# Rescheduling the start, the quarter boundaries and the hand-over between halves of a fused Mamba and mixture-of-experts layer

**Profiler page.** The page is one execution under the profiler, slowest core; times in us unless marked ns, Lnnn a source line. Parts: engine busy times, 40 slices in busy tenths (PEclk is TensorE's granted clock), DMA queues, the critical chain, the costliest instruction groups (busy, mean ns, idle before and its releaser), DMA issues.

```text
span 2695.1 us, 29141 instructions; the slowest of 8 cores (2654.4 to 2695.1 us)
## 1 busy us (share of the span) xinstructions
PE 1561.3 (58%) x7632; PEld 762.5 (28%) x7736; DVE 1914.5 (71%) x1546; ACT 1585.9 (59%) x2925; POOL 369.7 (14%) x302
## 2 busy tenths in 40 slices
PE   2725345444454544454555476557678777469995
PEld 1202111111122211121222233224444433236662
DVE  1198899997556999997669999979788993220003
ACT  4545666554477666565776677577476763234453
POOL 0000000000000400000004121001644430212220
PEclk9957577776786877777867789778889998779998
DMA  8299576677554374484311333523375646989975
GB/s 171 86 171 150 82 106 103 95 112 156 141 154 101 56 131 103 99 161 110 111 42 43 97 103 108 157 86 111 108 233 195 237 168 191 268 271 313 306 242 201
DMA packets 83696, 396.11 MB, mean 147 GB/s; under 512 B 21420, under 2 KB 30252, under 8 KB 55240
## 3 DMA queue, kind: packets, MB, share of 16 engines
q0 software_dynamic: 26272, 183.69, 32.4%
q1 hardware_dynamic: 57256, 210.47, 25.0%
HBM read 424.62 MB, written 123.64 MB: 203 GB/s over the span
## 4 chain that ended last, share of the span: by engine, by line
issue 32%; PE 23%; DMA 17%; DVE 14%; ACT 10%; POOL 1%; DVEq 1%; ACTq 0%; SPq 0%; another core or an unknown queue 0%; POOLq 0%
PE ps_y L1600 6%; DVE abv L1127 5%; PE ps_a L1629 5%; DVE hv L1116 4%; PE ps_f L1511 4%; DMA scr_y<-ysc,sinfo 4%; DMA xt<-x 4%; PE ps_c L1646 3%; ACT abv L1406 2%; PE ps_f L1548 2%; DMA wr<-scr_out 2%; DMA bcrep<-scr_bc 2%; DMA scr_x<-xt 1%; DMA wa<-scr_e 1%; DVE h_last L1125 1%
## 5 line engine op out<-in xcount | busy, mean ns | idle before, releaser
L1116 DVE TENSOR_TENSOR_SCAN hv<-abv 128x2056 f16<-128x2056 f16 x256 | 1136.6, 4440 | 94.8 <-ACT abv L1406 77.2
L1406 ACT ACTIVATE abv<-ds,kc 128x512 f16<-128x512 f16 x1024 | 654.7, 711 | 73.3 <-DVE hv L1116 54.9
L1600 PE MATMUL ps_y<-abv,km 128*128 128x512 f16 x1024 | 354.8, 481 | 474.9 <-DVE abv L1127 474.8
L1106 DVE TENSOR_TENSOR abv<-ds,bcrep 128x2048 f16<-128x2048 f16 x256 | 309.3, 1208 | 60.2 <-PE ps_y L1600 31.8
L1127 DVE TENSOR_TENSOR abv<-hv,bcrep 128x2048 f16<-128x2048 f16 x256 | 312.1, 1219 | 4.3 <-DMA bcrep<-scr_bc 4.3
L1511 PE MATMUL ps_f<-xlnT,wr 128*128 128x512 bf16 x856 | 252.1, 448 | 82.8 <-ACT zr L1288 57.4
L1600 PEld LDWEIGHTS ps_y<-abv,km 128*128 128x128 f16 x1024 | 103.4, 111 | 657.1 <-issue 613.1
L1646 PE MATMUL ps_c<-wa,hT 128*128 128x512 bf16 x773 | 200.3, 411 | 47.4 <-DMA wa<-scr_e 25.2
L1001 DVE BATCH_NORM_STATS2 bst<-ps_f 128x6 f32<-128x512 f32 x6 | 4.2, 698 | 282.2 <-PE ps_f L1666 282.2
L1372 ACT ACTIVATE hT<-ps_a,b 128x256 bf16<-128x256 f32 x304 | 126.4, 469 | 120.2 <-PE ps_a L1629 117.2
L1597 PE MATMUL ps_y<-xr,dd 128*128 128x512 f16 x64 | 31.7, 495 | 245.9 <-DVE zr L1134 245.9
(11 more groups left out here) (223 smaller groups left out, 2017.8 us busy)
## 6 DMA issues: line engine op xcount, KB each, us to landing
wa<-scr_e POOLq DMA_DIRECT2D x68, 1024.0 KB, 7.7
scr_e<-e_w POOLq DMA_DIRECT2D x30, 2048.0 KB
wr<-scr_in SPq DMA_DIRECT2D x24, 1024.0 KB, 6.2
bcrep<-scr_e SPq DMA_DIRECT2D x20, 1024.0 KB
xt<-x SPq DMA_DIRECT2D x32, 512.0 KB, 5.5
bcrep<-scr_bc SPq DMA_DIRECT2D x32, 512.0 KB, 12.5
wa<-scr_e SPq DMA_DIRECT2D x16, 1024.0 KB
wr<-scr_out SPq DMA_DIRECT2D x14, 1024.0 KB, 7.1
```

Of the source, the lines that this page charges most:

```text
L1106: v.tensor_mul(bv[:, step % 2, :, 2:T + 2], wdt[:, s_ % 2, :].unsqueeze(1).broadcast_to((128, 4, T)), brep[:, 4 * j:4 * j + 4, :]).then_in ...
L1116: v.tensor_tensor_scan(hv[:].rearrange("p n t -> p (n t)"), av[:, step % 2].rearrange("p n t -> p (n t)"), bv[:, step % 2].rearrange("p n ...
L1406: inst = s.activation(av[:, step % 2, n, 2:T + 2], dtv[:, s_ % 2, :], ACT.Exp, scale=k_a[:, g, 4 * j + n:4 * j + n + 1])
L1600: inst = t.matmul(YB[:], k_eyh, bv[:, step % 2, n, 2:T + 2], start=False, stop=(j == 3 and n == 3))
```

**Old kernel.**

| what | value |
|---|---|
| median of 3 runs | 2697.74 us (2690.74 to 2734.24) |
| profiled execution | 2696.86 us, span of its slowest core 2695.1 us |
| spans of the 8 cores | 2654.4 to 2695.1 us |
| busy: TensorE, VectorE, ScalarE, GpSimd | 58%, 71%, 59%, 14% |
| VectorE scans | 256 of 4440 ns, 1136.6 us |
| ScalarE decays | 1024 of 711 ns, 654.7 us |
| HBM read, written | 424.62 MB, 123.64 MB |

**Reference program.**

```
# x: (8, 2048, 1024) f32; d_inner 2048, 16 states, 15 experts, top 3
def mamba(u):
    x_, z = split(u @ in_proj_w)                       # 1024 -> 2 * 2048
    x_ = silu(causal_conv1d(x_, conv_w) + conv_b)      # 4 taps, per channel
    bcd = x_ @ x_proj_w                                # B (16), C (16), dt (1)
    dt = softplus(bcd[..., -1:] * dt_w + dt_b);  A = -exp(A_log)
    h_t = exp(dt * A) * h_{t-1} + (dt * x_) * B_t      # 2048 channels x 16 states
    y_t = sum_n h_t * C_t
    return ((y + x_ * D) * silu(z)) @ out_proj_w
def ffn(u):
    shared = relu(u @ sW1 + sb1) @ sW2 + sb2
    top_p, top_i = top_k(softmax(u @ router_W + router_b), 3)
    return shared + sum over the 3 chosen experts of top_p * (relu(u @ eW1 + eb1) @ eW2 + eb2)
x = x + layernorm(mamba(layernorm(x)))
x = x + layernorm(ffn(layernorm(x)))
```

**Change tried.** Beginning: constants are issued first, the four blocks of x are loaded at once (blocks 2 and 3 into the room `ds`), and the input weights of groups 1 to 3 are loaded when these have landed. The silu of four channel groups follows each fourth convolution, the x projection waits for it in four parts, dt is copied and stored ahead of B and C, and the first silu of z moves to step 1 (`siluz`, placed at 1 instead of -1).

Boundaries (quarters 1 and 2): output projections 4 to 7, the second and third norms, gate projections, the first norm of the next quarter and its loads move some steps later, and the input projections go from every 2 steps to every 1.5. The shared units start 5 steps later and the second part of them takes the same pieces at other steps; the first three routed units start 6 steps later.

Norms: the third norm's row sum comes out of VectorE's residual operation (`accum_out`), which saves one ScalarE pass over the row; the second norm has two small operations fewer.

Last expert: the second half begins with expert 14, the last one of the first half, whose weights are still in buffer 0, and goes on with experts 0 to 13.

Sums of the first half: block 0 at step `LAST + 5`, beside the last output projection, block 1 at the end of unit `S14`, the others as before, with their loads moved to match.

```
 (make_units)
-        run([(0, 15, 2 * q, 0)], each(64 * q + 77, 1))
-        run([(0, 15, 2 * q + 1, 0)], each(64 * q + 85, 1))
-    run([(0, e, 0, 0) for e in range(3)], each(128 + 37, 1, 1, 1, 1, 2))
+        run([(0, 15, 2 * q, 0)], each(64 * q + 82, 2))
+        run([(0, 15, 2 * q + 1, 0)], each(64 * q + 90, 1))
+    run([(0, e, 0, 0) for e in range(3)], each(128 + 43, 1, 2))
...
-    run([(1, e, 0, (0, 2, 1, 3)[e % 4]) for e in range(NE)], each(s + 8, 1))
+    run([(1, (NE - 1 + n) % NE, 0, (0, 2, 1, 3)[n % 4]) for n in range(NE)], each(s + 8, 1))
 (comb_steps)
-        out[(0, b)] = UNITS[E0].at[("mT", 0)] - 8 + b
+        out[(0, b)] = (LAST + 5 if b == 0 else UNITS[S14].at[("w2", 1, 1)] if b == 1
+                       else UNITS[E0].at[("mT", 0)] - 8 + b)
 (make_plan)
-    for b in range(4):
-        p.put(p.act, -1, "silux", 0, b)
+            if g % 4 == 0:
+                p.put(p.act, -1, "silux", 0, g // 4 - 1)
...
-                p.put(p.pe, o + 1 + i, "op", q - 1, i // 4, i % 4)
-                p.put(p.act, o + 2 + i, "ev_op", q - 1, i // 4, i % 4)
+                n = o + 1 + i if q == NQ - 1 or i < 4 else o + 3 + i
+                p.put(p.pe, n, "op", q - 1, i // 4, i % 4)
+                p.put(p.act, n + 1, "ev_op", q - 1, i // 4, i % 4)
...
-                p.put(p.act, o + 8 + tb, "norm2", q - 1, tb)
-                p.put(p.dve, o + 9 + tb, "x2", q - 1, tb)
-                p.put(p.act, o + 10 + tb, "norm3", q - 1, tb)
+                n = o + 8 + tb if q == NQ - 1 else o + 11 + tb + 3 * (tb // 2)
+                p.put(p.act, n, "norm2", q - 1, tb)
+                p.put(p.dve, n + 1 + (q < NQ - 1), "x2", q - 1, tb)
+                p.put(p.act, n + 2 + (q < NQ - 1), "norm3", q - 1, tb)
...
-                n = o + 9 + i // 2 if q < NQ - 1 else o + 9 + i % 4 + 15 * (i // 4)
+                n = o + (13 if q else 9) + i // 2 if q < NQ - 1 else o + 9 + i % 4 + 15 * (i // 4)
...
-                n = o + 16 + (3 * tb + 1) // 2
+                n = o + (22 if q else 16) + (3 * tb + 1) // 2
                 p.put(p.act, n, "norm1", q + 1, tb)
...
-                p.put(p.pe, o + 23 + 2 * g, "xin", q + 1, g)
+                n = o + 30 + 3 * g // 2 if q else o + 23 + 2 * g
+                p.put(p.pe, n, "xin", q + 1, g)
 (sp_prog)
+            for n in range(2, 4):
+                sy.dma_start(xrow(n), x_in[n * 128:(n + 1) * 128, :]).then_inc(d_wo3[n - 2], 16)
 (pool_prog)
             for mg in range(4):
+                if mg == 1:
+                    for n in range(2):
+                        g.wait_ge(d_xt[n], 16)
+                        g.wait_ge(d_wo3[n], 16)
                 g.dma_start(w_first[:, mg, :], w_in[mg]).then_inc(d_wx[mg], 16)
 (dve_prog, x2, quarters 0 to 2)
+                    v.scalar_tensor_tensor(xt[:, x_n % 2, :], usl(q, tb), mv2[:, tb, 3:4], xt[:, x_n % 2, :],
+                                           AL.mult, AL.add, accum_out=mv3[:, n % 2, 0:1]).then_inc(v_x2, 1)
 (act_prog, norm3)
-                    stats(xt[:, x_n % 2, :], mv, xl[:, l_n % 2, :])
+                    chain(s.activation(mv[:, 2:3], mv[:, 0:1], ACT.Identity, scale=-1.0 / D))
+                    chain(s.activation(xl[:, l_n % 2, :], xt[:, x_n % 2, :], ACT.Square, bias=mv[:, 2:3],
+                                       accum_out=mv[:, 1:2]))
+                    rstd(mv, 1.0 / D)
 (pe_prog, w1 and w2)
-                if c % 2 == 0:
+                if c % 2 == 0 and LOAD_IX[i]:
                     t.wait_ge(e_done(i, 0, c // 2), 16 * LOAD_IX[i])
 (comb)
-                done = E0 if h == 0 else len(UNITS)
+                done = (S14 if b == 0 else E0) if h == 0 else len(UNITS)
 (loads for the sums)
-            soon = UNITS[S14].at[("w1", 0)] if b < 4 else comb_steps()[(h, b - 4)] + 4
+            soon = LAST + 2 if b < 2 else UNITS[S14].at[("w1", 0)] if b < 4 else comb_steps()[(h, b - 4)] + 5
```

More of the change, by code:

```diff
@@ L176, in make_plan @@
         p.put(p.act, -1, "ev_zin", 0, g)
-    p.put(p.act, -1, "siluz", 0, 0)
+    p.put(p.act, 1, "siluz", 0, 0)
     for q in range(NQ + 1):
@@ L182, in make_plan @@
             for i in range(8):
-                p.put(p.pe, o + 1 + i, "op", q - 1, i // 4, i % 4)
-                p.put(p.act, o + 2 + i, "ev_op", q - 1, i // 4, i % 4)
+                n = o + 1 + i if q == NQ - 1 or i < 4 else o + 3 + i
+                p.put(p.pe, n, "op", q - 1, i // 4, i % 4)
+                p.put(p.act, n + 1, "ev_op", q - 1, i // 4, i % 4)
             for tb in range(4):
-                t = o + 11 + tb if tb < 2 else UNITS[shared(2 * q - 2)].at[("w1", 3)] + tb - 1
-                p.put(p.act, o + 8 + tb, "norm2", q - 1, tb)
-                p.put(p.dve, o + 9 + tb, "x2", q - 1, tb)
-                p.put(p.act, o + 10 + tb, "norm3", q - 1, tb)
+                n = o + 8 + tb if q == NQ - 1 else o + 11 + tb + 3 * (tb // 2)
+                t = n + 3 + 2 * (q < NQ - 1) if tb < 2 else UNITS[shared(2 * q - 2)].at[("w1", 3)] + tb - 1
+                p.put(p.act, n, "norm2", q - 1, tb)
+                p.put(p.dve, n + 1 + (q < NQ - 1), "x2", q - 1, tb)
+                p.put(p.act, n + 2 + (q < NQ - 1), "norm3", q - 1, tb)
                 p.put(p.pe, t, "x3T", q - 1, tb)
@@ L223, in make_plan @@
             for g in range(NG):
-                p.put(p.pe, o + 23 + 2 * g, "xin", q + 1, g)
-                p.put(p.act, o + 24 + 2 * g, "ev_xin", q + 1, g)
-                p.put(p.pe, o + 25 + 2 * g, "conv", q + 1, g)
-                p.put(p.act, o + 26 + 2 * g, "ev_conv", q + 1, g)
+                n = o + 30 + 3 * g // 2 if q else o + 23 + 2 * g
+                p.put(p.pe, n, "xin", q + 1, g)
+                p.put(p.act, n + 1, "ev_xin", q + 1, g)
+                p.put(p.pe, n + 2, "conv", q + 1, g)
+                p.put(p.act, n + 3, "ev_conv", q + 1, g)
                 if g % 4 == 3:
-                    p.put(p.act, o + 26 + 2 * g, "silux", q + 1, g // 4)
+                    p.put(p.act, n + 3, "silux", q + 1, g // 4)
             p.put(p.pe, o + 57, "xproj", q + 1)
@@ L269, in make_plan @@
         p.put(p.pe, s, "comb", h, b)
+        first = (h, b) == (0, 0)
         p.put(p.dve, s + 1, "st4", h, b)
-        p.put(p.act, s + 1, "norm4", h, b)
+        p.put(p.act, s + 1 + first, "norm4", h, b)
         p.put(p.dve, s + 3, "fin", h, b)
@@ L529, in xs, with xrow @@
             return (16 * q + g) % XR
+        def xrow(n):
+            if 2 <= n < 4:
+                return ds[:, (n - 2) * D:(n - 1) * D]
+            return xt[:, n % 2, :]
         def xg(a):
@@ L564, in banks @@
         def banks(h, b):
-            return (FB, CB, AB)[b % 3]
+            return ((CB, FB, AB) if h == 0 else (FB, CB, AB))[b % 3]
         def fbk(task):
@@ L606, in load_xt @@
                 kind, a, b = od.xt[n]
-                if n >= 2:
+                if n >= 4:
                     pk, pa, pb = od.xt[n - 2]
@@ L650, in store_bc @@
                 sy.wait_ge(a_bc, q + 1)
+                sy.dma_start(scr_dt[q:q + 1, :], bcd[32:33, :]).then_inc(d_bcs, 16)
                 sy.wait_ge(a_fev, od.f[("xproj", q)] + 1)
                 sy.dma_start(scr_bc[q], bch[:]).then_inc(d_bcs, 16)
-                sy.dma_start(scr_dt[q:q + 1, :], bcd[32:33, :]).then_inc(d_bcs, 16)
                 sy.wait_ge(d_bcs, 32 * (q + 1))
@@ L761, in store_out @@
                 sy.dma_start(out_t[blk * 128:(blk + 1) * 128, :], xc(h, b)).then_inc(d_xc[b], 16)
+            sy.dma_start(kc[:], pk_c).then_inc(d_c, 16)
             load_xt(0)
             load_xt(1)
-            sy.dma_start(kc[:], pk_c).then_inc(d_c, 16)
             sy.dma_start(km[:], pk_m).then_inc(d_m, 16)
+            for n in range(2, 4):
+                sy.dma_start(xrow(n), x_in[n * 128:(n + 1) * 128, :]).then_inc(d_wo3[n - 2], 16)
             sy.dma_start(k_fst, pk_f).then_inc(d_f, 16)
-            load_xt(2)
-            load_xt(3)
-            sy.dma_start(bcs, e_b2).then_inc(d_f, 16)
+            sy.dma_start(bcs, e_b2).then_inc(d_b1, 16)
             sy.dma_start(b1[:].rearrange("p e n -> p (e n)"), e_b1).then_inc(d_b1, 16)
@@ L786, in sp_prog @@
                 load_c(0, j)
-            sy.wait_ge(d_f, 32)
+            sy.wait_ge(d_f, 16)
             for h in range(2):
@@ L813, in sp_prog @@
                     n_unit += 1
-                while n_dg < 48 and n_dg // 16 == q_ and r_ >= 20 + 2 * (n_dg % 16):
+                while n_dg < 48 and n_dg // 16 == q_ and r_ >= (26 + 3 * (n_dg % 16) // 2 if q_ else 20 + 2 * (n_dg % 16)):
                     load_dg(n_dg)
@@ L829, in sp_prog @@
                         n_xt += 1
[L830 to L836, removed]
+                    for tb in range(4):
+                        at = 10 + tb if q_ == NQ - 1 else 14 + tb + 3 * (tb // 2)
+                        if r_ == at:
+                            store_x2(q_ - 1, tb)
+                            if tb < 2:
+                                load_xt(n_xt)
+                                n_xt += 1
+                        if r_ == at + 1:
```

(61 more changed lines are left out.)

**After the run.** New time over old: 0.9495, so faster.

The changed kernel takes 2558.38 us, the median of four runs (2558.09 to 2610.33), against 2697.77 us (2690.74 to 2734.24) of the kernel before. Some executions of either kernel run one to three per cent longer, with a lower granted clock on one die; the ratios of this document compare only the others, and this one is 0.9495, 95% interval 0.9473 to 0.9517.

What follows compares the result with a forecast made beforehand. The bound was VectorE's loop of 256 scan steps of about 7 us plus its idle time at the start, quarter boundaries and tail. 2697.7 - 14 - 56 - 15 = 2613 us, range 2560 to 2662.

Steps and rivals of the forecast that it cites:

- 14 us from the beginning: Before the first scan: earlier first projection about 8 us, silu passes inside the loop about 5.5, plus the moved z silu.
- 56 from the boundaries: Quarter boundaries: spreading work over some six more steps and dropping one pass per third norm removes 56 of 159 us.
- 15 from the tail: Between the halves: two sums begin earlier and 4 MB less is loaded, together taken as 15 us.
- some 159 us of VectorE idle time at the two boundaries: First two quarter boundaries: all VectorE waits of the two stretches, given as 94.6 and 64.3 us.
- more work there than its free time: Quarter boundaries: ScalarE was said to have more work than its free time while VectorE waits for its decays and dt.
- a bit over a third: Quarter boundaries: share of the 159 us of waits expected to go, 56 us.
- The forecast's one named stall: Quarter boundaries: the third block's norm stands right behind a load that itself waits for a store; no separate size.
- where 8 were forecast: Beginning: loading four blocks of x at once should bring the first projection forward by about 8 us.
- two of the eight sums begin earlier, so blocks four and five no longer wait: Tail, between the halves: claimed these waits vanish while six and seven still wait; part of the 15 us.
- the weight load left out: Tail, between the halves: 4 MB less to load, counted within the 15 us without its own size.
- The way to the other side: Packed projections beside faster expert pieces keep TensorE and ScalarE late, losing all boundary gain: about 2720 us; slower by over 2%, 0.04.

**Why the forecast had the right direction and too small a size.**

The main cause of the measured 0.9495 is shown: the tasks at the two inner quarter boundaries stand later. With these placements alone put back, norms, beginning, expert order and sums unchanged, the kernel had a ratio of 0.9841 to the kernel before, and scans 65 to 95 and 129 to 159 took 592.4 us where the changed kernel takes 497.5 and the kernel before 599.1.

The forecast's sum, 14 us from the beginning, 56 from the boundaries and 15 from the tail, is 85 us; these stages gave 20.8, 101.6 and 5.8 us. That the time still came out at the edge of the range is due to the range's width, and a little to the tail, which missed to the other side.

**Boundaries: forecast 56 us, measured 101.6.** The forecast read the right rows, some 159 us of VectorE idle time at the two boundaries (the rows of the second add up to 63.7 us, not 64.3, which changes nothing), but explained them by ScalarE having "more work there than its free time", and so took "a bit over a third". That reading of the rows is the step that failed. ScalarE itself stood still for 81.4 us of the 220 us around the first boundary, for a projection whose weights were not there, for a row of x, and for a transposition. Each engine works through its tasks in order, so what was ready stood behind what was not: in the kernel before, when the row of x had landed after 20.96 us, the copy that TensorE had awaited for 25.81 us and the decays of the next scan followed at once. The Trainium skill says so in "PSUM — Partial Sum Buffer", section "Engine vs sequencer instructions": the queues of ScalarE and VectorE are strict FIFO, and matrix products keep program order. The traces agree: with output projections 4 to 7 put back two steps earlier and nothing else, one wait of 19.6 us for their weights appears on TensorE and one of 17.1 us on VectorE. Of the 158 us 101.6 went away, 94.9 of them by moving tasks later, where the forecast took about a third.

The pieces, each put back in the changed kernel: the output projections 25.1 us; the residual part (second norm, residual operation, third norm) 8.2 us alone and 5.4 us on top of them; the gate projections 26.2 us on top of both; the expert units nothing; the next quarter's first norm and input projections together the remaining 39 us, by difference, not separated. The forecast's one named stall, the third block's norm behind its load, is real, but it hangs on the output projections: with the residual part alone put back ScalarE's longest wait for a row of x was 13.3 us, as in the changed kernel (13.6), and with the output projections put back too it was 24.8 us. The expectation of 25 to 55 us for the residual part alone, written down before it ran, missed as well.

Not all waiting went. ScalarE still waits for the output projections about as long as before: within scans 65 to 95 35.7 us, against 37.9 (medians of the eight cores), while its wait for a transposition went from 12.5 us to nothing, that for a row of x from 26.3 to 18.0, and TensorE's for the projections' weights from 15.4 to 2.2.

**Norms.** They were put into the same 56 us without a size. Their old arithmetic is 18.2 us of ScalarE work, and with it alone put back the three boundaries took 14.9 us more. ScalarE's work does count, then, but it is a small part of what the boundaries gave.

**Beginning: forecast 14 us, measured 20.8.** On the slowest cores of the two profiles (22.0 us apart at the first scan) the first input projection starts 14.6 us earlier, where 8 were forecast. Of these, 6.8 us are the constants that the first transposition waits for: they are issued first now and landed at 16.5 us instead of 23.3, a term that the forecast did not have. Without it, an estimate from these rows, the four norms in a row would have brought 7.8 us, which is the forecast's 8. The stretch from there to the last convolution became 4.8 us longer (49.4 to 54.1 us), since TensorE now waits 4.9 us in it for what ScalarE does behind the silu passes; from the last convolution to the first scan it became 12.2 us shorter (31.4 to 19.2 us), which is the silu passes and an earlier dt. The parts were not undone one by one.

**Tail: forecast 15 us, measured 5.8.** The step that failed is that "two of the eight sums begin earlier, so blocks four and five no longer wait" would shorten the chain. The wait in front of block four did go (28.0 us before, none after), but the waits moved to the blocks behind it: block five went from 2.2 to 10.8 us, six from 5.7 to 16.4, seven from 2.5 to 12.2, so that TensorE waited 39.4 us for rows of the sums where it had waited 38.4 (slowest cores; medians of the eight cores 37.8 and 42.7). With the early sums taken back the tail was 4.8 us shorter (456.4 against 461.2 us; cores differ by some 10 us), so they bring nothing that the runs can show. What did help was the weight load left out, which the forecast mentioned only beside: with it back the tail took 19.1 us more, and with it left out but the sums as before, 10.6 us less than the kernel before. Why the early sums cost time is open. The queue that issues all loads stood longer in front of unfinished stores with them (some 63 us against 42), but not longer in all.

**The way to the other side**, at 2720 us, did not come. Scans 159 to 193, where the first routed experts run beside the packed projections, became 4.9 us longer. With the expert units back on their old steps, on top of other parts, they took 246.2 us instead of 248.2, and with the packed projections and the first norm back as well 243.5, so the projections have at most 2.7 us of it.

**What to carry to other kernels.**

Where an in-order engine feeds the bottleneck, ask of every idle microsecond whether the engine in between was working or waiting. Here waiting for a DMA or for a third engine was largely cured by moving the tasks a few slots later. Stalls close together can stand in for each other, so undo the pieces one on top of the other before adding them up. In a stretch where many transfers share the time, a transfer left out can be worth time even if nothing waits for its data, and starting work earlier there can cost more than it brings: measure the two with and without each other.

**What the runs showed of the hardware.**

A row sum taken along by VectorE is nearly free: the residual operation over 128x1024 elements takes 1278 ns with the accumulator and 1281 ns without, and the accumulator's read adds 82 to 84 ns, while the pass that it replaces takes ScalarE 1.06 us and 0.19 us for its read. And the time of one transfer says little about the next: between the halves a store of half a megabyte took from 2.7 to 31.9 us from issue to landing in the kernel before and from 2.3 to 23.7 us after the change (42 or 43 stores of all cores, medians 12.6 and 12.9 us), so a price read from one such row, like the 24.30 us of one store in the chain before, is the price of a place in the traffic and not of a store.
